# Turned source in halves, a later x store, and an undivided bias shift in a one-core attention and MLP kernel

## The chip, the core and the metric

The kernel runs on one core of a Trainium2 chip. The metric is the time of one execution on the device, in microseconds (us). Each engine of the core has its own instruction stream: TensorE (PE; its weight loads are listed apart as PEld), VectorE (DVE), ScalarE (ACT), GpSimd (POOL) and SyncE (SP), which here issues nearly all DMA transfers. They meet only at semaphores, and each runs its own stream in order.

## What is computed

`src` is 16 sequences of 512 rows with 256 columns. The reference, cut to what matters:

```python
def attention(x):                       # 16 heads of 16 columns
    q, k, v = split(x @ qkv_w + qkv_b)
    qf, kf = elu(q) + 1, elu(k) + 1
    kv = einsum('bhnd,bhne->bhde', kf, v);  z = kf.sum(axis=2)      # the state
    y = einsum('bhnd,bhde->bhne', qf, kv) / max(einsum('bhnd,bhd->bhn', qf, z), 1e-6)
    return y @ out_w + out_b
def block(src):
    x = src + attention(layer_norm(src, g1, be1))
    return x + gelu(layer_norm(x, g2, be2) @ w1 + b1) @ w2 + b2
x = norm(src + block(src))
Wq = clip(round(W / (mean(abs(W)) + 1e-5)), -1, 1)                  # for W1 and W2
out = norm(x + relu(x @ Wq1 + b1f) @ Wq2 + b2f)
```

## The kernel before

The work is done in two phases. The attention phase takes the 16 sequences one after the other (`attention_step(i)`, i from 0 to 15, on every engine), and writes x to DRAM (`x_dram`). The MLP phase reads x back and does both MLPs, sequence by sequence, in a loop. Each product is made of float32r parts, a high and a low one (`_h`, `_l`), in three passes.

Within attention step i, TensorE does in this order: four tiles of K and V (into two banks of `pH`, in turn, so tile t waits until `k_tile` of tile t - 2 has emptied its bank), the transposes of `y_sb` (the second half of which `divide(i - 1, 1)` on VectorE has to have written), the Q product, the state (`pO`, L1329), the output projection of sequence i - 1, and the numerators (L1357: first into `pH`, then into `pT`). Below, step i is the time from the start of the numerators into `pT` of step i - 1 to that of step i.

From step 2 on the normalised source of the next sequence is not transposed by TensorE. It goes another way, here called the exchange:

- VectorE turns it in blocks of 32 x 32, in two instructions for the two halves of the columns (`blocks_of`, L256), into `src_blocks`, half of a buffer that held w1 (`w1_raw`, in the profile `w_raw`);
- SP writes it to DRAM (L338), waits until that has landed, and reads it back in four parts (L341) into `src_turned`;
- ScalarE makes the high part (`split_src`, L578), VectorE the low part (`low_src`, L870). Then VectorE adds the residual of sequence i - 1 (L798), makes the denominators and divides the first half of y, and takes K tile 0 of the next step (`k_tile`, L804).

SP has one more transfer before the exchange in each step, the store of x of sequence i - 2 (`store_x`, L354), and one behind it, the load of the source three sequences ahead (L349). `residual(i - 1)` may write `x_sb` only when that store has landed.

`kv_state` on VectorE masks the state: `kvm`, then one small instruction for each half of the columns with the sums (L830), then the two products with `bv_mask`.

`shift_w1` (TensorE, L1395, products of one column) and `shift_b1` (VectorE, L983) prepare the bias of the first MLP. Half of it is done behind the state of step 0 and half ahead of the state of step 1.

No table or planner sets the order: it is the order of the calls in the code.

## Time and profile before

| | us |
|---|---|
| three timed runs, median | 861.57 |
| lowest and highest | 861.57, 861.83 |
| the profiled execution | 861.18 |
| its span, first to last instruction | 859.4 |
| TensorE busy | 849.3 (99%) |
| VectorE busy | 725.4 (84%) |
| ScalarE busy | 526.2 (61%) |
| granted TensorE clock, mean | 0.997 |

The span is 1.8 us shorter than the time of the same execution. TensorE is the engine to watch: its busy time is nearly the whole span, so what counts is the few places at which it waits. Since ends of matmuls are modelled, short waits show better in the rows of the weight loads (PEld) and in how far apart the same instruction starts in two steps. The attention phase ends at about 262 us, the rest is the MLP phase.

### The profile page before, as it was taken

Reading aid. Unit: us, or ns where it says so; the run is one execution under the profiler, and the core shown is the slowest. Engines: PE = TensorE matmul, PEld = TensorE weight load, DVE = VectorE, ACT = ScalarE, POOL = GpSimd, SP = SyncE. Lnnn points to the kernel's source line nnn. Section 1 sums busy time; section 2 is a strip of 40 time slices with the busy share of each in tenths; the row PEclk is TensorE's granted clock in tenths of the full one; section 3 lists DMA queues with packets and bytes.
Section 4 is the critical chain, followed back from the end, with each engine's and each line's share of the span. In section 5 each row is a group of like instructions: output and inputs, shape, how many; then the busy total and the mean of one; then the engine's idle time right before and its main releaser. Section 6 shows DMA issues by size and latency. Waiting matters only on the chain.

```text
span 859.4 us, 17035 instructions
## 1 busy us (share of the span) xinstructions
PE 849.3 (99%) x5853; PEld 736.3 (86%) x5853; DVE 725.4 (84%) x1762; ACT 526.2 (61%) x933; POOL 279.7 (33%) x286
## 2 busy tenths in 40 slices
PE   9999999999999999999999999999999999999997
PEld 7888888888888788988889888888988889888896
DVE  7889899999978798887878878788887878878776
ACT  4667667676665747475574846657475574845724
POOL 1032344533324414324053240424314152240421
PEclk9999999999999999999999999999999999999999
DMA  9224334343412122314222252322323223152201
GB/s 325 81 99 162 134 137 158 118 146 133 172 50 74 50 74 74 123 64 156 76 95 100 70 161 78 103 98 73 134 77 131 97 74 122 49 171 73 74 26 49
DMA packets 45690, 91.56 MB, mean 107 GB/s; under 512 B 4944, under 2 KB 29392, under 8 KB 45648
## 3 DMA queue, kind: packets, MB, share of 16 engines
q1 hardware_dynamic: 45232, 90.20, 30.7%
q10 hardware_dynamic: 416, 0.80, 0.3%
q8 instruction: 26, 0.43, 0.2%
q14 instruction: 16, 0.13, 0.0%
HBM read 52.71 MB, written 38.27 MB: 106 GB/s over the span
## 4 chain that ended last, share of the span: by engine, by line
PE 88%; DVE 5%; DMA 3%; ACT 2%; issue 1%; SPq 0%; POOL 0%; POOLq 0%; DVEq 0%; ACTq 0%
PE pH L1289 33%; PE pO L1440 14%; PE pO L1482 13%; PE pH L1462 13%; PE pO L1445 7%; PE pO L1289 2%; PE pT L1279 2%; PE pH L1357 2%; PE pT L1357 1%; DMA xhat_blocks<-w_raw 1%; DMA w_raw<-xhat_blocks 1%; PE pO L1329 1%; DVE xT_l L870 1%; DVE x_sb L798 1%; DVE uT_l L1192 0%
## 5 line engine op out<-in xcount | busy, mean ns | idle before, releaser
L306 POOL TENSOR_TENSOR rstd<-veps,half 128x4 f32<-128x4 f32 x62 | 74.7, 1204 | 396.0 <-DVE veps L299 394.3
L1440 PE MATMUL pO<-w_hl,hT_h 128*128 128x512 f32 x512 | 132.5, 395 | 0.0
L1066 DVE TENSOR_TENSOR hT_l<-pH,hT_h 128x512 fp32r<-128x512 f32 x128 | 87.0, 690 | 47.7 <-ACT hT_h L687 47.2
L682 ACT ACTIVATE pH<-pH,b1c 128x512 f32<-128x512 f32 x128 | 84.7, 662 | 51.4 <-PE pH L1289 44.1
L1440 PEld LDWEIGHTS pO<-w_hl,hT_h 128*128 128x128 f32 x512 | 91.5, 188 | 17.0
L732 ACT ACTIVATE u_sb<-pH,cols 128x512 f32<-128x512 f32 x128 | 86.9, 690 | 24.1 <-PE pH L1462 24.1
L1192 DVE TENSOR_TENSOR uT_l<-u_sb,uT_h 128x512 fp32r<-128x512 f32 x128 | 88.5, 693 | 6.0 <-ACT uT_h L736 1.8
L699 ACT ACTIVATE x1T_h<-x 128x512 fp32r<-128x512 f32 x28 | 16.2, 624 | 112.8 <-DMA x<-x_blocks 112.8
L1289 PE MATMUL pH<-x1T_h,w_h 128*128 128x512 f32 x256 | 79.3, 391 | 0.2 <-DVE x_sb L798 0.2
L687 ACT ACTIVATE hT_h<-pH 128x512 fp32r<-128x512 f32 x128 | 76.6, 599 | 4.0
L1289 PE MATMUL pH<-x1T_l,w_h 128*128 128x512 f32 x256 | 79.0, 390 | 0.0
L1462 PE MATMUL pH<-x2T_h,fq 128*128 128x512 f32 x256 | 78.7, 391 | 0.2 <-ACT x2T_h L556 0.2
L1289 PE MATMUL pH<-x1T_h,w_l 128*128 128x512 f32 x256 | 78.9, 389 | 0.0
L1462 PE MATMUL pH<-x2T_l,fq 128*128 128x512 f32 x256 | 78.5, 390 | 0.0
L1445 PEld LDWEIGHTS pO<-w_hl,hT_l 128*128 128x128 f32 x512 | 68.0, 188 | 5.6
L1482 PE MATMUL pO<-fq,uT_h 128*128 128x256 f32 (+1 forms) x511 | 69.8, 277 | 0.1
L1445 PE MATMUL pO<-w_hl,hT_l 128*128 128x256 f32 x512 | 68.8, 277 | 0.0
L1482 PE MATMUL pO<-fq,uT_l 128*128 128x256 f32 x496 | 66.3, 276 | 0.0
L1482 PEld LDWEIGHTS pO<-fq,uT_h 128*128 128x128 f32 x511 | 64.6, 188 | 1.7 <-DVE uT_h L1187 0.3
L1482 PEld LDWEIGHTS pO<-fq,uT_l 128*128 128x128 f32 x496 | 60.8, 188 | 0.0
L1462 PEld LDWEIGHTS pH<-x2T_h,fq 128*128 128x128 f32 x256 | 47.5, 188 | 11.3 <-DVE hT_l L1066 0.9
L1289 PEld LDWEIGHTS pH<-x1T_l,w_h 128*128 128x128 f32 x256 | 48.0, 188 | 10.4 <-DVE x1T_l L788 0.4
(171 smaller groups left out, 1834.3 us busy)
## 6 DMA issues: line engine op xcount, KB each, us to landing
x_blocks<-blocks SPq DMA_DIRECT2D x28, 512.0 KB, 2.6
src_sb<-src_dram SPq DMA_DIRECT2D x16, 512.0 KB, 4.3
x_dram<-x_sb SPq DMA_DIRECT2D x16, 512.0 KB, 2.7
x_in<-x_dram SPq DMA_DIRECT2D x16, 512.0 KB, 3.6
r_sb<-src_dram SPq DMA_DIRECT2D x16, 512.0 KB, 3.3
out_dram<-o_sb SPq DMA_DIRECT2D x15, 512.0 KB, 3.3
x<-x_blocks SPq DMA_DIRECT2D x56, 128.0 KB, 2.9
x_turned<-x_blocks SPq DMA_DIRECT2D x56, 128.0 KB, 3.0
```

The costliest lines, as they stand in the source:

```text
L306: nc.gpsimd.tensor_tensor(rstd[n][:], veps[n][:], half4[:], ALU.pow).then_inc(scale_done[n], 1)
L682: nc.scalar.activation(pH[:, m % 4], pH[:, m % 4], ACT.Gelu, bias=b1c[:, m:m + 1]).then_inc(g_done, 1)
L687: nc.scalar.activation(hT[0][:, m], pH[:, m % 4], ACT.Copy).then_inc(hh_done, 1)
L732: nc.scalar.activation(u_sb[:, m], pH[:, m % 4], ACT.Relu, bias=cols[:, COL_FB1 + m:COL_FB1 + m + 1]).then_inc(u_done, 1)
L1066: nc.vector.tensor_tensor(hT[1][:, m], pH[:, m % 4], hT[0][:, m].bitcast(F32), ALU.subtract).then_inc(hl_done, 1)
L1192: nc.vector.tensor_tensor(uT[1][:, m], u_sb[:, m], uT[0][:, m].bitcast(F32), ALU.subtract).then_inc(ul_done, 1)
L1289: mm = nc.tensor.matmul(out_ap, lhs(a, w, c), rhs(a, w, c), start=n == 0 and c == 0, stop=n == 2 and c == chunks - 1)
L1357: mm = nc.tensor.matmul((pQ if t < 2 else pT)[:, t % 2, c * D:c * D + KW], qf[:, c, t * P:(t + 1) * P], kvz[:, c], start=True, stop=True)
L1440: return nc.tensor.matmul(pO[:, t % 2], hT[0][:, m, t * P:(t + 1) * P], w2_hl[:, m], start=m == 0, stop=m == M - 1)
L1445: nc.tensor.matmul(pO[:, t % 2, 0:D], hT[1][:, m, t * P:(t + 1) * P], w2_hl[:, m, 0:D], start=False, stop=False)
L1462: mm = nc.tensor.matmul(pH[:, m % 4], fq1[:, c, m * P:(m + 1) * P], x2T[a][:, c], start=a == 0 and c == 0, stop=a == 1 and c == C - 1)
L1482: return nc.tensor.matmul(bank[:, columns], uT[a][:, m, t * P:(t + 1) * P], fq2[:, m, columns], start=a == 0 and m == 0, stop=a == 1 and m ...
```

## The change

Four things, none of which changes what is computed.

- In steps 2 to 14 VectorE turns the source in two separate calls: the first half stands behind K tile 0, where `divide(i - 1, 1)` stood, and the second behind K tile 1; `divide(i - 1, 1)` comes behind the second half. Signals to SP are given at the second half, as before.
- SP issues the store of x behind the exchange's five transfers, ahead of the source load.
- The sums' columns of the state (`kvz`) are made in one instruction instead of two.
- `shift_w1` is done whole behind the state of step 0, all into one bank, and `shift_b1` whole behind step 0, without its wait for the state.

```diff
@@ sync, attention_step
-                if i >= 2:
-                    store_x(i - 2)
                 if turns:
                     sp.wait_ge(blocks0_done, i + 2 - DIRECT)
                     sp.dma_start(xhat_blocks, src_blocks).then_inc(s_blocks0, 16)
                     sp.wait_ge(s_blocks0, 16 * (i + 2 - DIRECT))
                     for j in range(P // Q):
                         sp.dma_start(*turned_quadrant(src_turned, xhat_blocks, j)).then_inc(s_turned0, 16)
+                if i >= 2:
+                    store_x(i - 2)
@@ vector, kv_state
-                for c in range(C):
-                    nc.vector.tensor_scalar(kvz[:, c, P:KW], mask[:, P:KW], st[:, c, GB:GB + 1], None,
-                                            ALU.mult).then_inc(kvz_done, 1)
+                nc.vector.tensor_tensor(kvz[:, :, P:KW], mask[:, P:KW].rearrange("p (o n) -> p o n", o=1)
+                                        .broadcast_to([P, C, HC]), st[:, :, GB:GB + 1].broadcast_to([P, C, HC]),
+                                        ALU.mult).then_inc(kvz_done, 1)
@@ vector, src_blocks_of and attention_step
-            def src_blocks_of(j):
+            def src_blocks_of(j, c):
...
-                if exists(i, 1):
+                if late:
+                    src_blocks_of(i + 1, 0)
+                elif exists(i, 1):
                     divide(i - 1, 1)
                 k_tile(i, 1)
-                if exists(i, DIRECT - 1) and ahead:
-                    src_blocks_of(i + 1)
+                if late:
+                    src_blocks_of(i + 1, 1)
+                    divide(i - 1, 1)
@@ vector and tensor, the bias shift
-            def shift_b1(half):
+            def shift_b1():
...
-            shift_b1(0)
-            attention_step(1, lambda: scale_w1(0), lambda: scale_w1(1), lambda: shift_b1(1))
+            shift_b1()
+            attention_step(1, lambda: scale_w1(0), lambda: scale_w1(1))
...
-            attention_step(0, behind_state=lambda: shift_w1(0))
+            attention_step(0, behind_state=shift_w1)
             pe.wait_ge(wsplit, 2 * C + 2)
-            attention_step(1, before_state=lambda: shift_w1(1), behind_state=lambda: pe.wait_ge(b1c_done, 1))
-            attention_step(2, before_state=lambda: pe.wait_ge(b1c_done, 2))
+            attention_step(1, behind_state=lambda: pe.wait_ge(b1c_done, 1))
```

VectorE's stream in step 2 (and alike in steps 3 to 14), from the denominators of the second half to K tile 2, before:

```order
L847 RECIPROCAL rden<-den 128x32
L804 TENSOR_TENSOR k1<-pH,row_k1 128x256
L853 TENSOR_TENSOR y_sb<-pT,rden 128x512
L804 TENSOR_TENSOR k1<-pH,row_k1 128x256
L256 STREAM_TRANSPOSE w1_raw<-xhat 128x4x4x32 x2
L804 TENSOR_TENSOR k1<-pH,row_k1 128x256
```

The same place after the change:

```order
L847 RECIPROCAL rden<-den 128x32
L804 TENSOR_TENSOR k1<-pH,row_k1 128x256
L256 STREAM_TRANSPOSE w1_raw<-xhat 128x4x4x32
L804 TENSOR_TENSOR k1<-pH,row_k1 128x256
L256 STREAM_TRANSPOSE w1_raw<-xhat 128x4x4x32
L853 TENSOR_TENSOR y_sb<-pT,rden 128x512
L804 TENSOR_TENSOR k1<-pH,row_k1 128x256
```

The division of y (L853) has moved behind both halves of the turning, and each half stands one instruction earlier than it would undivided.

SP's stream in steps 3 and 4, the difference (before with -, after with +):

```order
 L349 DMA src_sb<-src_dram 128x1024
+L336 DMA xhat_blocks<-w1_raw 128x1024
+L339 DMA w1_raw<-xhat_blocks 32x4x256 x4
 L354 DMA x_dram<-x_sb 128x1024
-L338 DMA xhat_blocks<-w1_raw 128x1024
-L341 DMA w1_raw<-xhat_blocks 32x4x256 x4
```

The write and the four reads of the exchange now stand ahead of the store of x.

TensorE's stream around the state of step 1, before:

```order
L1289 MATMUL pH<-xT_l,wqkv_h 128x512 x2
L1395 MATMUL pO<-cols,w1_raw 128x1 x8
L1329 MATMUL pO<-v_sb,kf 32x34 x32
L1279 MATMUL pT<-ident,xhat 128x128 x8
L1289 MATMUL pO<-wout_h,yT_h 128x256 x2
```

After:

```order
L1293 MATMUL pH<-xT_l,wqkv_h 128x512 x2
L1333 MATMUL pO<-v_sb,kf 32x34 x32
L1283 MATMUL pT<-ident,xhat 128x128 x8
L1293 MATMUL pO<-wout_h,yT_h 128x256 x2
```

The eight products of the bias (sixteen in the profile, which lists each float32 product twice) have left step 1; they stand with the other eight behind the state of step 0.

## Rows read from the trace of the kernel before

**Rows 1.** Waits of PEld, 60 to 260 us: us in total, times, longest.

```profile
PEld pH L1289 <- DVE k L804: 4.4, 9, 0.8
```

**Rows 2.** Busy time by stretch, steps 5, 6, 7, 9, 12 and 13.

```profile
core 0: us, PE busy (x) PEld busy (x) DVE busy (x) ACT busy (x) POOL busy (x), PEclk, DMA share, GB/s
90.04:105.76 15.72, 15.33 (x151) 12.67 (x150) 13.87 (x34) 10.43 (x23) 5.96 (x10) 1.00 0.38 133
105.76:121.47 15.71, 15.34 (x150) 12.65 (x149) 14.66 (x35) 11.21 (x24) 5.95 (x10) 1.00 0.39 136
121.47:136.74 15.27, 14.99 (x150) 12.74 (x149) 14.19 (x35) 10.04 (x22) 6.88 (x10) 1.00 0.41 141
151.52:166.29 14.77, 14.77 (x150) 12.82 (x149) 13.95 (x35) 10.14 (x22) 6.87 (x10) 1.00 0.41 142
195.81:211.56 15.75, 15.38 (x153) 13.01 (x152) 14.97 (x39) 10.80 (x21) 4.69 (x9) 1.00 0.40 140
211.56:226.64 15.08, 15.04 (x150) 12.74 (x149) 14.37 (x36) 8.81 (x17) 5.63 (x9) 1.00 0.49 172
```

**Rows 3.** Chain that ended last, 60 to 260 us: start, us, what.

```profile
80.97 2.58 DMA xhat_blocks<-w_raw
...
84.88 4.47 DMA w_raw<-xhat_blocks
...
96.67 4.22 DMA xhat_blocks<-w_raw
...
102.22 2.84 DMA w_raw<-xhat_blocks
```

**Rows 4.** Timeline of DVE, then of PE, in the undisturbed step 10.

```profile
166.26 0.69 DVE L798 TENSOR_TENSOR x_sb<-pO,src_sb 128x512 f32<-128x512 f32 x1
...
169.63 0.68 DVE L853 TENSOR_TENSOR y_sb<-pT,rden 128x512 f32<-128x512 f32 x1
170.59 0.42 DVE L804 TENSOR_TENSOR k<-pH,row_k 128x256 f32<-128x256 f32 x1 [0.28 <-ACT v_sb L583]
170.94 1.29 DVE L256 STREAM_TRANSPOSE w_raw<-xhat 128x512 f32<-128x512 f32 x2
...
172.72 1.03 PE L1279 MATMUL pT<-ident,y_sb 128*128 128x128 f32 x8
```

**Rows 5.** Timelines of SP (steps 9 and 11) and, last, of ACT (step 9).

```profile
161.88 0.43 SPq L349 DMA_DIRECT2D src_sb<-src_dram  x1
...
190.94 1.75 SPq L341 DMA_DIRECT2D w_raw<-xhat_blocks  x4
...
164.35 1.15 ACT L578 ACTIVATE xT_h<-w_raw 128x512 fp32r<-128x512 f32 x2 [0.20 <-DMA w_raw<-xhat_blocks]
```

**Rows 6.** DMA queues in 86.0:86.5, 97.5:98.0, 163.0:163.4, 187.8:188.1: packets, MB, share.

```profile
q8 instruction: 1, 0.02, 12.6%
...
q8 instruction: 1, 0.02, 11.6%
...
q8 instruction: 1, 0.02, 31.6%
...
q8 instruction: 1, 0.02, 19.4%
```

**Rows 7.** Timelines of PE and, in the last row, of DVE, steps 0 and 1.

```profile
24.66 1.58 PE L1279 MATMUL pT<-ident,xhat 128*128 128x128 f32 x8 [1.07 <-ACT xhat L562]
38.22 1.84 PE L1395 MATMUL pO<-cols,w_raw 128*128 128x1 f32 x16
...
39.98 0.77 PE L1329 MATMUL pO<-v_sb,kf 128*32 128x34 f32 x64
...
45.30 1.09 PE L1357 MATMUL pT<-kvz,qf 128*128 128x136 f32 x8
...
42.88 1.28 DVE L788 TENSOR_TENSOR xT_l<-pT,xT_h 128x512 fp32r<-128x512 f32 x2
```

**Rows 8.** All 16 source loads (L349): from issue to landing.

```profile
DMA to landing us min/median/max: 4.0/4.3/7.5
```

More of the change, by code:

```diff
@@ L250, in last_high, with blocks_of @@
             return (uh_act, m // 2 + 1) if m % 2 == 0 else (uh_done, M * (S - 1) + m // 2 + 1)
-        def blocks_of(source, result):
-            for c in range(C):
+        def blocks_of(source, result, chunks=range(C)):
+            for c in chunks:
                 last = nc.vector.transpose(result.rearrange("p (j c t r) -> p c t j r", c=C, t=T, r=Q)[:, c],
@@ L493, in mlp_step @@
                     if not back:
-                        pool.wait_ge(kvz_done, 2 * C * S)
+                        pool.wait_ge(kvz_done, (C + 1) * S)
                     else:
@@ L828, in kv_state @@
                                         .broadcast_to([P, C, G, GB]), ALU.mult).then_inc(kvm_done, 1)
-                for c in range(C):
-                    nc.vector.tensor_scalar(kvz[:, c, P:KW], mask[:, P:KW], st[:, c, GB:GB + 1], None,
-                                            ALU.mult).then_inc(kvz_done, 1)
+                nc.vector.tensor_tensor(kvz[:, :, P:KW], mask[:, P:KW].rearrange("p (o n) -> p o n", o=1)
+                                        .broadcast_to([P, C, HC]), st[:, :, GB:GB + 1].broadcast_to([P, C, HC]),
+                                        ALU.mult).then_inc(kvz_done, 1)
                 dve.wait_ge(kvm_done, i + 1)
@@ L857, in divide @@
                     ALU.mult).then_inc(y_done, 1)
-            def src_blocks_of(j):
-                dve.wait_ge(xhat_done, T * (j + 1))
-                if exists(j, DIRECT + 1):
-                    dve.wait_ge(s_blocks0, 16 * (j - DIRECT))
-                blocks_of(xhat, src_blocks).then_inc(blocks0_done, 1)
+            def src_blocks_of(j, c):
+                if c == 0:
+                    dve.wait_ge(xhat_done, T * (j + 1))
+                    if exists(j, DIRECT + 1):
+                        dve.wait_ge(s_blocks0, 16 * (j - DIRECT))
+                last = blocks_of(xhat, src_blocks, (c,))
+                if c == C - 1:
+                    last.then_inc(blocks0_done, 1)
             def low_src(j):
@@ L976, in scale_w1 @@
                                         cols[:, COL_G2 + c:COL_G2 + c + 1], None, ALU.mult).then_inc(w1_scaled, 1)
-            def shift_b1(half):
-                dve.wait_ge(b1_mm, half + 1)
-                dve.wait_ge(s_mm, half + 1)
-                part = slice(half * M // 2, (half + 1) * M // 2)
-                nc.vector.tensor_tensor(b1c[:, part], (pS if half else pA)[:, SIDE:SIDE + M][:, part],
-                                        cols[:, COL_B1:COL_B1 + M][:, part], ALU.add).then_inc(b1c_done, 1)
+            def shift_b1():
+                dve.wait_ge(b1_mm, 1)
+                nc.vector.tensor_tensor(b1c[:], pA[:, SIDE:SIDE + M], cols[:, COL_B1:COL_B1 + M],
+                                        ALU.add).then_inc(b1c_done, 1)
             def abs_total():
@@ L1346, in attention_step @@
                     out_projection(i - 1, pA, pKV[:, 0], o_mm)
-                pe.wait_ge(kvz_done, 2 * C * (i + 1))
+                pe.wait_ge(kvz_done, (C + 1) * (i + 1))
                 pe.wait_ge(qf_done, 2 * i + 2)
@@ L1387, in _, with shift_w1 @@
             pe.wait_ge(wsplit, 2 * C)
-            def shift_w1(half):
+            def shift_w1():
                 pe.wait_ge(bq_done, 2 * C)
                 pe.wait_ge(s_w1, 16)
-                for m in range(half * M // 2, (half + 1) * M // 2):
+                for m in range(M):
                     for c in range(C):
-                        mm = nc.tensor.matmul((pS if half else pA)[:, SIDE + m:SIDE + m + 1], w1_raw[:, c, m * P:(m + 1) * P],
+                        mm = nc.tensor.matmul(pA[:, SIDE + m:SIDE + m + 1], w1_raw[:, c, m * P:(m + 1) * P],
                                               cols[:, COL_BE2 + c:COL_BE2 + c + 1], start=c == 0, stop=c == C - 1)
@@ L1402, in abs_over_partitions @@
                 nc.tensor.matmul(pS[:, SIDE:SIDE + 2], ones[:], abs_tot[:], start=True, stop=True).then_inc(thr_mm, 1)
-            attention_step(0, behind_state=lambda: shift_w1(0))
+            attention_step(0, behind_state=shift_w1)
             pe.wait_ge(wsplit, 2 * C + 2)
-            attention_step(1, before_state=lambda: shift_w1(1), behind_state=lambda: pe.wait_ge(b1c_done, 1))
-            attention_step(2, before_state=lambda: pe.wait_ge(b1c_done, 2))
-            for i in range(3, LIMITS):
+            attention_step(1, behind_state=lambda: pe.wait_ge(b1c_done, 1))
+            for i in range(2, LIMITS):
                 attention_step(i)
```

## The prediction

> **What bounds the kernel now.** I read the page first: TensorE is busy for 99% of the span, so the engine rows can't show what is left. The waits of the weight loads come next [rows 1]: nine times in the attention phase a K and V tile waits for `k_tile`, 4.4 us together. Then I cut the phase into steps, from one start of the numerators into `pT` to the next [rows 2]. An undisturbed step (9) takes 14.77 us, all of it TensorE's work. Steps 5, 6, 7, 12 and 13 take 0.95, 0.94, 0.50, 0.98 and 0.31 more: 3.68 us. The MLP phase has TensorE in its chain nearly without a gap and the change hardly touches it, so what can be won lies in these 3.68 us, in a few tenths of step 15 (a wait of the same kind), and in steps 0 and 1.
>
> Why are the long steps long? The chain of waits [rows 3] leads from K tile 0 of one step through the exchange and the work behind it to K tile 0 of the next, without touching TensorE, twice in a row, and the two steps that it holds up take 15.72 and 15.71 [rows 2]: that is its round. In the first its last read took 4.47 from issue to landing against 2.84 in the second; in the second the write took 4.22 against 2.58. With short legs the round is 15.72 - 1.63 = 14.09, just under the 14.77 that TensorE needs. So the exchange has 0.68 to spare, and one leg longer by 1.63 costs 0.95.
>
> The long legs have something in common: a packet of the queue that the profile calls "instruction" starts inside them [rows 6]. One starts between 97.5 and 98.0, and the write issued at 96.67 lands at 100.89 (it holds up step 6). One starts between 187.8 and 188.1, and the write of step 11 is down just before 190.94 [rows 5] (step 12). One starts between 86.0 and 86.5, and the read lands at 89.35 (step 5). The landing comes some 3 us after the packet each time. The packet in 163.0 to 163.4 is as large, but it fell late into the reads of step 9: ScalarE could take them at 164.35 [rows 5], some 1.2 after the packet's start, and step 10 is undisturbed. It seems a leg is caught only if the packet starts well ahead of its usual landing.
>
> **The change part by part.**
>
> Turning in halves. In the undisturbed step [rows 4] the division (L853) runs at 169.63, then VectorE idles 0.28 until ScalarE releases K tile 1 at 170.59, and the two turning instructions start at 170.94. They start about 0.61 apart (1.29 with the tail of the second). The first half takes the place of the division, which is about as long, so K tile 1 starts as before; the second half is ready one instruction earlier. The write's issue moves forward by 0.61 us. The round shortens to 14.09 - 0.61 = 13.48, 1.29 below TensorE's 14.77.
>
> What pays for it: `divide(i - 1, 1)` ends later. It would end near 170.94 + 0.61 + 0.68 = 172.23, and TensorE's transposes of `y_sb` begin at 172.72 [rows 4], their first weight load a little earlier. About 0.4 is left, so I cost it at 0. K tile 2 moves by less than 0.1, in front of an idle stretch of VectorE. If that cover were gone, each 0.1 would cost 13 x 0.1 = 1.3 us.
>
> What the 0.61 gives. If long legs stay as long, each still costs 1.63 - 1.29 = 0.34: three single hits leave 1.0 and the gain is 3.68 - 1.0 = 2.7. But I take the packets to follow the program, and so TensorE's progress, not the exchange (some code has to be fetched as the engines go on; an assumption). The packet in 97.5 to 98.0 starts about 1.4 before the write's usual landing at 99.25. Against TensorE that write moves forward by only some 0.3, since without the stall K tile 1 waits for ScalarE as in rows 4, so it would land about 1.1 after the packet's start, which is the case of step 9. The packet in 187.8 to 188.1 starts 1.6 before the usual landing, and here the whole 0.61 counts: 1.0 to 1.1. The one in 86.0 to 86.5 would start 0.9 before the read's landing. So I expect these hits to miss, if narrowly. Step 7's stall stays in part, 0.3 (VectorE's own chain to the numerators), and of step 13's 0.2 (the thresholds on VectorE). The gain is 3.68 - 0.5 = 3.2, and 0.2 in step 15. Bounds: 0 (the legs end where the packet lets them) and 3.9.
>
> The store of x. The write is no longer issued behind it. With the store issued just ahead a write took 2.58 [rows 3], the shorter of its two durations, so I take 0. In its new place the store is issued where the source load was. It has to land before `residual` starts, at 166.26 in the step of rows 4 and 5. Issued at 161.88 - 0.61 = 161.27 it may take 4.99. The nearest row is the source load, issued from the same place: 4.0 at the least, 4.3 in the median, 7.5 at the longest [rows 8]. Most stores would be in time; one or two that meet a packet would land late, of which VectorE can make up little. I take 0.3 us in all, between 0 and 1.5. The source load goes out 0.4 later and lands perhaps 2 later, many us before its statistics are wanted. SP waits for nothing new: the add on GpSimd that releases the store is done long before the reads are out. In step 13 SP waits for 12 stores before the first load of the MLP phase. That wait now ends later, and the load with it; its data are wanted only behind K tile 3 of step 14, so I cost it at 0.
>
> The Trainium skill, "DMA: Bandwidth & Descriptors", section "Queues, rings and completion order", states that a transfer's semaphore is written only after every earlier write of that DMA engine, across its queues. By that rule the write's signal would also wait for a store ahead of it; the 2.58 of rows 3 shows no such price, whereas the landings behind the packets of rows 6 agree with it.
>
> The sums' columns in one instruction. It saves VectorE about 0.1 per step, on the way to the second Q feature tile, in front of numerators that mostly don't wait. 0, and at most 0.1 in the few steps where they do, which is in the 0.3 and 0.2 above.
>
> The bias shift. In step 1 the products take from 38.22 to 39.98 [rows 7], 1.76 from start to start, and these go. The same 1.76 are added to step 0, ahead of transposes that idle 1.07 for `xhat` [rows 7], so 0.69 stays there. In step 1 the numerators into `pT` would start at 45.30 - 1.76 = 43.54, but need `xT_l`, which ended at 42.88 + 1.28 = 44.16. VectorE loses the wait of `shift_b1` for the state (I take 0.3) and 0.1 of the sums, so `xT_l` ends near 43.76 and costs 0.25 with its signal. Net: 1.76 - 0.69 - 0.25 = 0.8, between 0.3 and 1.2.
>
> **Sum.** 3.2 + 0.2 - 0.3 + 0.8 = 3.9. Against the profiled execution: 861.18 - 3.9 = 857.3. The median of the three runs is 0.39 above that execution, so I say 861.57 - 3.9 = **857.7**. About 0.2% (1.7 us) is what a measurement of this kernel can tell from no change.
>
> **Rivals.**
>
> A. Long legs stay or new ones arise, with their length: three or four hits at 0.34 instead of none. 857.7 + 1.1 = 858.8. For it: the packets don't go away, and the moved transfers may meet others. Against: the offsets above.
>
> B. The change doesn't do what it says where it matters: a leg that meets a packet ends some 3 us after the packet, whenever it was issued. Then steps 5, 6 and 12 keep their stalls, and only the bias, part of step 7 and step 15 are won: 861.57 - 1.3 = 860.3. For it: the landings some 3 us after the packet. Against: step 9's reads, which landed on time with a packet 1.2 before. The rule of the Trainium skill named above would give this time if the signal is always the last write of its engine.
>
> C. The store becomes the late transfer. If it lands 5.2 to 5.3 after its issue in each step, 0.1 to 0.2 a step are given back by `residual`, beyond the slack named in D: 857.7 + 13 x 0.17 = 859.9. For it: the longest source load took 7.5, and the DMA engines are busy with the reads just ahead. Against: the median of 4.3.
>
> D. The same mechanism, stronger, ends on the other side. VectorE has about 0.15 of slack between `residual` and K tile 0. From a landing of 4.99 + 0.15 = 5.14 on each step pays in full; at 5.65 it is 0.5 x 13 = 6.6, and 857.7 - 0.3 + 6.6 = 864.0. The change turns into a loss beyond some 5.6 per store.
>
> E. Nothing is met and the bias hides better: 857.7 - 0.3 - 0.5 - 0.4 = 856.5.
>
> **How the numbers follow.** Forecast 0.47, A 0.17, B 0.13, C 0.10, D 0.05, E 0.08. The range 856.5 to 860.3 takes in the forecast, A, C, E and the bound of B, and leaves out D and the rims. Faster by over 0.2% means below 859.85: forecast, A, E and some of C and B, 0.77. Within 0.2%: 0.18. Slower by over 0.2%: 0.05.
>
> **What would show it.** Right: steps 5, 6 and 12 at 14.8 to 15.1; nearly no weight load waiting for `k_tile`; ScalarE's `xT_h` (L578) rarely waiting for the read; the write issued about 0.6 earlier against K tile 1; the state of step 1 directly behind the Q product; `divide` at 0.4 before the transposes. Wrong: `residual` (L798) idle on the store in many steps (C, D); transposes of `y_sb` with a wait; steps 5, 6 and 12 unchanged (B); all steps longer than 14.77 by the same amount, which I have no mechanism for.

## The result and the profile after

The changed kernel takes 856.9 us in the median of four runs (856.27 to 857.65), beside 861.7 for the kernel before on the same chip (four runs, 861.57 to 863.09). The ratio on record is 0.9938, with a 95% interval of 0.9917 to 0.9959: 5.3 us faster, between 3.5 and 7.2 (the two medians themselves are 4.8 apart). A second comparison, below, gave 0.9941 (0.9926 to 0.9957), 5.1 us. The forecast was a gain of 3.9. Its sign and its order are right; its size is 1.4 too small, and 5.3 below 861.57 is 856.2, just under the range's low end.

The profiled execution of the changed kernel took 857.65, the highest of its four runs, with a span of 855.8. I read it in the same order as the one before.

Where the time went, first as two stretches: from the numerators into `pT` of step 1 to those of step 15, and the rest. Busy time by stretch, the kernel before (stretch, us, busy of each engine, clock, DMA share, GB/s):

```profile
45.30:257.35 212.05, 210.58 (x2084) 179.60 (x2082) 191.50 (x462) 143.97 (x286) 77.66 (x121) 1.00 0.38 133
257.35:859.40 602.05, 595.98 (x3407) 520.03 (x3407) 498.14 (x1198) 358.84 (x604) 196.07 (x148) 1.00 0.27 91
```

The same two stretches of the kernel after:

```profile
45.93:253.87 207.94, 207.42 (x2084) 179.59 (x2083) 190.80 (x449) 144.33 (x287) 75.94 (x122) 1.00 0.39 135
253.87:855.80 601.93, 595.89 (x3407) 519.94 (x3407) 498.38 (x1198) 358.86 (x604) 195.81 (x148) 1.00 0.27 91
```

Steps 2 to 15 take 4.11 us less, the MLP phase the same (0.12 less), and the start is 0.63 later. The steps one by one, which answer to [rows 2] (steps 5, 6, 7, 9, 12, 13 and, new, 15):

```profile
90.69:106.07 15.38, 15.06 (x151) 12.61 (x150) 14.50 (x34) 11.23 (x25) 5.88 (x10) 1.00 0.38 128
106.07:120.67 14.60, 14.60 (x150) 12.74 (x149) 13.85 (x34) 10.02 (x22) 6.24 (x10) 1.00 0.44 156
120.67:135.30 14.63, 14.63 (x150) 12.77 (x149) 13.77 (x34) 10.30 (x23) 6.23 (x10) 1.00 0.44 145
...
149.94:164.57 14.63, 14.63 (x151) 12.78 (x150) 13.78 (x34) 10.31 (x23) 6.24 (x10) 1.00 0.42 146
...
193.83:208.59 14.76, 14.76 (x153) 13.14 (x151) 13.91 (x37) 10.13 (x20) 4.63 (x9) 1.00 0.43 153
208.59:223.46 14.87, 14.87 (x151) 12.69 (x149) 14.17 (x34) 9.14 (x18) 4.98 (x9) 1.00 0.34 120
...
238.06:253.87 15.81, 15.81 (x159) 13.55 (x157) 11.63 (x26) 10.50 (x19) 4.46 (x4) 1.00 0.09 35
```

Step 6 has lost its stall whole (15.71 to 14.60), step 12 nearly (15.75 to 14.76); step 5 kept 0.75 of it, and step 15 went from 16.09 to 15.81. What no step of the forecast said is in step 9: the undisturbed step itself went from 14.77 to 14.63.

The waits of the weight loads, 60 to 260 us, answer to [rows 1] (us in total, times, longest), 4.4 in nine times before:

```profile
PEld pH L1293 <- DVE k L804: 2.5, 5, 0.8
```

The timelines of VectorE and, in the last row, of TensorE, in the undisturbed step 10, answer to [rows 4]:

```profile
167.90 0.70 DVE L256 STREAM_TRANSPOSE w_raw<-xhat 128x512 f32<-128x512 f32 x1
168.86 0.43 DVE L804 TENSOR_TENSOR k<-pH,row_k 128x256 f32<-128x256 f32 x1 [0.26 <-ACT v_sb L583]
169.21 0.70 DVE L256 STREAM_TRANSPOSE w_raw<-xhat 128x512 f32<-128x512 f32 x1
169.83 0.65 DVE L853 TENSOR_TENSOR y_sb<-pT,rden 128x512 f32<-128x512 f32 x1
...
171.02 1.03 PE L1283 MATMUL pT<-ident,y_sb 128*128 128x128 f32 x8
```

This part went as drawn: K tile 1 still waits for ScalarE (0.26 against 0.28), the division ends at 170.48, and 0.54 are left before the transposes of `y_sb`, which don't wait.

The timeline of SP in steps 5 and 11 answers to [rows 5]; the reads are issued when the write has landed:

```profile
96.48 0.32 SPq L336 DMA_DIRECT2D xhat_blocks<-w_raw  x1
100.14 1.27 SPq L339 DMA_DIRECT2D w_raw<-xhat_blocks  x3
...
184.58 0.32 SPq L336 DMA_DIRECT2D xhat_blocks<-w_raw  x1
187.84 1.27 SPq L339 DMA_DIRECT2D w_raw<-xhat_blocks  x3
```

The two writes took 3.6 and 3.2 instead of the 2.6 of an undisturbed one, so packets were met here too. They started inside 97.0 to 97.2 and 184.7 to 184.8 (DMA queues in these stretches: packets, MB, share):

```profile
q8 instruction: 1, 0.02, 28.8%
...
q8 instruction: 1, 0.02, 63.2%
```

The landings at 100.1 and 187.8 come 3.0 us after the packets, as in [rows 6], although one write was issued about 0.6 ahead of its packet and the other at nearly the same moment. The hits did not miss. They cost nothing all the same in this profile. In the second profile of the same program, below, the last read of step 4 took 5.27 and step 5 then 15.97, and the write of step 5 took 4.17 and step 6 then 15.06.

Steps 0 and 1, which answer to [rows 7], timeline of TensorE:

```profile
21.84 4.13 PE L1399 MATMUL pO<-cols,w_raw 128*128 128x1 f32 x30
25.84 1.95 PE L1283 MATMUL pT<-ident,xhat 128*128 128x128 f32 x8
...
40.47 0.77 PE L1333 MATMUL pO<-v_sb,kf 128*32 128x34 f32 x64
...
45.93 1.19 PE L1361 MATMUL pT<-kvz,qf 128*128 128x136 f32 x8
```

The state of step 1 now stands directly behind the Q product, but the numerators of step 1 start at 45.93, later than the 45.30 of before. The windows around the start say why: the granted clock of 24 to 31 us was 0.76 before and was 0.54 here, so more of this stretch ran at the lower of the clock's two levels (1.2 instead of 2.4 GHz). The stretch in the kernel after:

```profile
24.00:31.00 7.00, 7.00 (x36) 7.00 (x37) 4.19 (x12) 3.71 (x8) 1.21 (x2) 0.54 0.23 91
```

The stores of x took from issue to landing (min/median/max), where [rows 8] have the source loads:

```profile
DMA to landing us min/median/max: 2.6/3.7/5.2
```

The median is 3.7, below the 4.99 that `residual` can bear. Two of them took more than that (5.2 and 5.1), and still nobody waited for one in this run.

### The profile page after: what moved, and what is told of

Its sections match the earlier page's. It is cut to its first block, busy times and chain, and to the rows that moved or that the text cites. A ratio compares the mean times of both kernels' runs of the same rounds, so it can differ in the third digit from the quotient of the medians.

```text
span 855.8 us, 17015 instructions
## 1 busy us (share of the span) xinstructions
PE 847.5 (99%) x5853; PEld 737.3 (86%) x5853; DVE 723.5 (85%) x1745; ACT 525.6 (61%) x933; POOL 277.6 (32%) x286
## 4 chain that ended last, share of the span: by engine, by line
PE 89%; DVE 5%; ACT 3%; DMA 2%; issue 1%; POOL 0%; SPq 0%; POOLq 0%; DVEq 0%; ACTq 0%
PE pH L1293 34%; PE pO L1485 13%; PE pH L1465 13%; PE pO L1443 13%; PE pO L1448 6%; PE pO L1293 2%; PE pT L1283 2%; PE pT L1361 2%; PE pH L1361 2%; PE pO L1333 1%; DVE uT_l L1196 1%; DMA w_raw<-xhat_blocks 1%; PE pO L1399 1%; DVE x_sb L798 1%; DVE bn L774 0%
```

## The experiments

Three questions: where the 0.15 of every undisturbed step comes from, which edit keeps the met packets from costing, and what the bias shift is worth. Each edit was first made alone in the kernel before, then taken out of the changed kernel. The table holds all runs; "steps 2 to 15" and the start of the numerators of step 1 are of the profiled execution, the clock is the one granted in 24 to 31 us of it. Medians are to be compared only with that of the kernel before in the same row.

| kernel | median | before | ratio (95%) | numerators, step 1 | clock | steps 2 to 15 |
|---|---|---|---|---|---|---|
| before (the profile ahead) | 861.57 | | | 45.30 | 0.76 | 212.1 |
| sums alone | 861.90 | 862.52 | 0.9990 (0.9977 to 1.0004) | 45.18 | 0.76 | 213.1 |
| halves alone | 860.89 | 862.52 | 0.9979 (0.9967 to 0.9992) | 45.56 | 0.76 | 213.7 |
| store alone | 860.22 | 862.52 | 0.9975 (0.9961 to 0.9989) | 45.04 | 0.76 | 211.1 |
| bias alone | 860.72 | 862.52 | 0.9974 (0.9961 to 0.9988) | 44.27 | 0.76 | 212.3 |
| all but sums | 857.61 | 862.51 | 0.9955 (0.9936 to 0.9973) | 44.80 | 0.76 | 209.1 |
| all but halves | 858.29 | 862.51 | 0.9953 (0.9936 to 0.9970) | 46.01 | 0.55 | 210.1 |
| all but store | 860.07 | 863.48 | 0.9965 (0.9953 to 0.9978) | 44.13 | 0.76 | 211.9 |
| all but bias | 857.25 | 862.51 | 0.9941 (0.9923 to 0.9959) | 45.48 | 0.76 | 207.9 |
| all four | 856.90 | 861.70 | 0.9938 (0.9917 to 0.9959) | 45.93 | 0.54 | 207.9 |
| all four, again | 858.25 | 863.48 | 0.9941 (0.9926 to 0.9957) | 43.17 | 1.00 | 209.6 |
| before, third small instruction | 863.63 | 862.51 | 1.0009 (0.9995 to 1.0022) | 45.78 | 0.76 | 214.0 |
| all four, copies in quarters | 856.67 | 863.48 | 0.9922 (0.9905 to 0.9939) | 44.23 | 0.76 | 207.2 |
| the same, bias divided | 857.72 | 863.48 | 0.9931 (0.9914 to 0.9947) | 45.68 | 0.76 | 208.0 |

Two cautions for the last column. One profile is one execution: the two profiles of the changed kernel differ by 1.7 us in it (207.9 and 209.6). And two of the profiled executions were the slowest of their kernel, "halves alone" with 863.10 (median 860.89) and "all but halves" with 859.96 (median 858.29).

### The sums' columns

The edit alone:

```diff
-                for c in range(C):
-                    nc.vector.tensor_scalar(kvz[:, c, P:KW], mask[:, P:KW], st[:, c, GB:GB + 1], None,
-                                            ALU.mult).then_inc(kvz_done, 1)
+                nc.vector.tensor_tensor(kvz[:, :, P:KW], mask[:, P:KW].rearrange("p (o n) -> p o n", o=1)
+                                        .broadcast_to([P, C, HC]), st[:, :, GB:GB + 1].broadcast_to([P, C, HC]),
+                                        ALU.mult).then_inc(kvz_done, 1)
```

> Only the sums' columns in one instruction. The trace of the changed kernel has undisturbed steps of 14.62 to 14.64 us where the kernel before has 14.77. Theory (VectorE sets the undisturbed step): the numerators wait for the last Q feature tile, and one instruction less ahead of it takes 0.14 us off each undisturbed step; steps 8 to 11 at 14.63, four to six other steps a little shorter, in all 1.0 to 1.6 us: 860.2. Rival (the shorter step comes from the store or the halves): steps 8 to 11 stay at 14.77 and the time at 861.6, as the prediction had it (0).

The median moved by 0.6 us, which the interval does not tell from nothing. In the profiled run step 8 took 14.63, but steps 7 and 9, just as undisturbed, took 14.69 and 14.71. In that run steps 10, 11 and 12 took 15.39, 15.75 and 15.67: the exchange was hit more often than before, and a step that the exchange holds up gains nothing from a shorter way to the numerators. So I took the edit out of the changed kernel, where few steps are held up (the diff is the one above, reversed):

> The kernel after the change, with the sums' columns of the state made in two instructions again (half, store and bias edits kept). Theory (in every undisturbed step the numerators waited some 0.14 us for VectorE, and the merged instruction is what frees them): undisturbed steps go back from 14.62-14.64 to 14.77 us; of the 5.3 us that the whole change gains, 1.6 to 1.8 are lost, so the time is 3.5 to 3.7 us below the kernel before. Rival (another of the edits, the halves or the store, takes the 0.14 out, or the 0.14 is a property of the run): undisturbed steps stay at 14.63 and the gain stays at 5 or more.

Its steps, from the windows of the profiled run (step 9 here; steps 6 to 11 all take 14.75 or 14.76):

```profile
149.13:163.88 14.75, 14.75 (x151) 12.91 (x150) 13.91 (x35) 10.30 (x22) 7.00 (x11) 1.00 0.42 142
```

14.75 instead of 14.62 to 14.64, and a gain of 3.9 us (0.45% of 862.5) instead of 5.3. The intervals of these two gains overlap widely, so what carries the reading is the step, not the median. And the other direction, the kernel before with one more small instruction:

```diff
                                             ALU.mult).then_inc(kvz_done, 1)
+                nc.vector.tensor_scalar(spare_z[:, i], mask[:, P:KW], st[:, 0, GB:GB + 1], None, ALU.mult)
```

> The kernel before, with a third small instruction of the same shape on VectorE behind the two that make the sums' columns of the state, into a spare buffer that nobody reads. Theory (VectorE's chain from the state to the second Q feature tile ends last, ahead of the numerators, in every undisturbed step): each undisturbed step is longer by one such instruction, 14.77 -> 14.85 to 14.92 us, steps 8 to 11 alike, and the time goes up by 0.8 to 2.0 us. Rival (numerators don't wait there, the chain has slack): steps stay at 14.77 and the time within 0.3 us of the kernel before.

Its undisturbed steps 7, 8 and 9 take 14.95, 14.92 and 14.87; the median went up by 1.1 us, with an interval of the ratio that just includes 1. The timelines show the chain. VectorE in the kernel before, step 10, and the last row TensorE's numerators:

```profile
178.36 0.37 DVE L830 TENSOR_SCALAR kvz<-mask,pO 128x8 f32<-128x8 f32 x2
178.63 0.62 DVE L834 SCALAR_TENSOR_TENSOR kvz<-bv_mask,pO,kvm 128x128 f32<-128x128 f32 x2
179.16 0.75 DVE L816 SCALAR_TENSOR_TENSOR qf<-pH,bq_one,eq 128x512 f32<-128x512 f32 x1
...
179.74 0.39 PE L1289 MATMUL pH<-wout_h,yT_l 128*128 128x256 f32 x2
180.06 1.17 PE L1357 MATMUL pH<-kvz,qf 128*128 128x136 f32 x8
```

The same place after the change:

```profile
176.66 0.16 DVE L829 TENSOR_TENSOR kvz<-mask,pO 128x16 f32<-128x16 f32 x1
176.78 0.62 DVE L834 SCALAR_TENSOR_TENSOR kvz<-bv_mask,pO,kvm 128x128 f32<-128x128 f32 x2
177.32 0.74 DVE L816 SCALAR_TENSOR_TENSOR qf<-pH,bq_one,eq 128x512 f32<-128x512 f32 x1
...
175.77 0.39 PE L1293 MATMUL pO<-wout_l,yT_h 128*128 128x256 f32 x2
...
178.04 0.40 PE L1293 MATMUL pH<-wout_h,yT_l 128*128 128x256 f32 x2
178.27 1.10 PE L1361 MATMUL pH<-kvz,qf 128*128 128x136 f32 x8
```

From the small instructions to the products with `bv_mask` it is 0.27 before and 0.12 after; the one instruction saves 0.15. TensorE's last pair of the output projection starts 0.32 ahead of the numerators before, and 0.23 after, which is the pace of those pairs; the row of the numerators itself is 0.07 shorter. Together that is the 0.15. TensorE waited here in every undisturbed step, for less than the waits of the weight loads list.

The 0.15 holds for one of two cases, which the step lengths alone hide. The matmuls of the output projection keep one of two paces, 0.113 or 0.118 us from one to the next, at a granted clock of 1.00 both times. The changed kernel had the faster one in steps 6 to 11 of its first profile and the slower one in its second, TensorE in step 10 there:

```profile
174.25 0.40 PE L1293 MATMUL pO<-wout_l,yT_h 128*128 128x256 f32 x2
...
176.84 1.09 PE L1361 MATMUL pH<-kvz,qf 128*128 128x136 f32 x8
```

From the same pair to the numerators it is 2.59 here and 2.50 above (175.77 to 178.27), and undisturbed steps take 14.69 instead of 14.63. The kernels with two small instructions take 14.75 to 14.79 at either pace, since a slower projection uses up part of the wait. So the one instruction is worth 0.15 of a step at the faster pace and only 0.06 at the slower one, which "all but sums" had as well. What sets the pace no run shows; "sums alone" changed it within one execution (step 8 at the faster one, steps 7 and 9 at the slower).

### The halves and the store

The halves alone are the hunks of `src_blocks_of` and `attention_step` in the diff ahead; in short:

```diff
-                if exists(i, 1):
+                if late:
+                    src_blocks_of(i + 1, 0)
+                elif exists(i, 1):
                     divide(i - 1, 1)
                 k_tile(i, 1)
-                if exists(i, DIRECT - 1) and ahead:
-                    src_blocks_of(i + 1)
+                if late:
+                    src_blocks_of(i + 1, 1)
+                    divide(i - 1, 1)
```

> Only the turning in halves, the store of x in its old place. Theory (room in the exchange): the round of the exchange is 0.6 us shorter, so a read or write that meets an instruction packet costs 0.3 instead of 0.95: steps 5, 6, 7 and 12 together 3.4 us of excess before, about 1 after: 859.2. Undisturbed steps stay at 14.77. Rival (the store has to move too): the excess stays above 2 us and the time above 860.3.

1.8 us (0.21%), less than expected, and the profiled run, the slowest of twelve, has no gain in steps 2 to 15. Both are what the rival has (excess above 2 us, time above 860.3). Its step 12 took 16.57, with both legs of the exchange long (in its chain the write that holds up step 12 takes 4.14 and the last read 4.09).

The store alone:

```diff
-                if i >= 2:
-                    store_x(i - 2)
                 if turns:
...
                         sp.dma_start(*turned_quadrant(src_turned, xhat_blocks, j)).then_inc(s_turned0, 16)
+                if i >= 2:
+                    store_x(i - 2)
```

> Only the store of x behind the exchange. Theory: the store ahead cost the write nothing unless an instruction packet met both, so little changes: 861.6 to 860.8, with the store landing 3.6 to 3.9 us after its issue and VectorE's residual never waiting for it. Rival (the moved store alone removes the long steps): step 6 or 7 falls by 0.5 or more and the time is below 860.5.

2.2 us (0.25%) less than the kernel before on its chip, which is what the rival has. Then each taken out of the changed kernel. Without the halves (the first diff reversed):

> The kernel after the change, with the source turned undivided behind K tile 1 and the division ahead of it, as before (store, sums and bias edits kept). Theory (the exchange had 0.7 us to spare and the halves give it 0.6 more, which is what keeps a leg that meets an instruction packet from holding up K tile 0): undisturbed steps at 14.63, but two or three steps with such a leg take 15.4 to 15.7 again; 1.3 to 2.5 us of the gain of 5.3 are lost. Rival (the store's new place alone frees the exchange): no step of 5 to 13 above 15.1 and at most 0.5 us lost.

The gain is 4.1 us (0.47%) instead of 5.1 to 5.3: 1.0 to 1.3 us are lost, the lower rim of what I expected or less, within overlapping intervals, and not in the way that I expected. Steps 5 and 6 take 15.15 and 14.64. What is long is step 3 (15.22), step 9 (15.25) and step 15 (16.81), and VectorE waits for something new (waits of DVE, 60 to 260 us):

```profile
DVE x_sb L798 <- DMA x_dram<-x_sb: 2.4, 4, 0.8
```

This is rival C, the store that becomes the late transfer. Chain of the same kernel around step 15:

```profile
234.77 5.76 DMA x_dram<-x_sb
...
240.62 1.29 DVE x_sb L798 x2
```

The store alone shows it too (1.7 us in four waits), the changed kernel in no step of its two profiles. Issued 0.6 earlier, thanks to the halves, the stores land in time. Without the store's new place (the second diff reversed):

> The kernel after the change, with the store of x issued ahead of the exchange again (halves, sums and bias kept). Theory (as predicted: the write is no faster without the store ahead of it, so the store's place is worth nothing in itself, and only decides which leg meets a packet): undisturbed steps at 14.63, long steps within 0.5 us of the changed kernel's in sum, time within 0.5 us of it. Rival (SP's issue of the store, 0.4 us or so, delays the write and eats into the exchange's room): the writes land 0.3 to 0.5 later against K tile 1, hits cost more, and 1 to 2 us of the gain of 5.3 are lost.

0.0035 of 863.48 is 3.0 won, instead of 5.1 for the changed kernel on the same chip: some 2 us are lost (1.8 by the medians, 860.07 and 858.25). Steps 6, 7, 11 and 12 take 15.73, 15.68, 15.44 and 15.83. The timeline of SP in steps 6 and 11 of this kernel:

```profile
109.22 0.36 SPq L354 DMA_DIRECT2D x_dram<-x_sb  x1
110.28 0.32 SPq L338 DMA_DIRECT2D xhat_blocks<-w_raw  x1
115.03 1.28 SPq L341 DMA_DIRECT2D w_raw<-xhat_blocks  x3
...
184.31 0.36 SPq L354 DMA_DIRECT2D x_dram<-x_sb  x1
185.37 0.32 SPq L338 DMA_DIRECT2D xhat_blocks<-w_raw  x1
190.16 1.27 SPq L341 DMA_DIRECT2D w_raw<-xhat_blocks  x3
```

DMA queues of this kernel in 110.7:111.0 and 185.8:185.9:

```profile
q8 instruction: 1, 0.02, 20.0%
...
q8 instruction: 1, 0.02, 58.0%
```

Each of these two writes is down 4.2 us after the packet, not 3.0 to 3.7 as in the two profiles of the changed kernel. The packet delays the store (in both cases it lands 3.0 after the packet), and the write comes 1.2 behind that. The third write that met a packet here, in step 5, landed 3.0 after it: its packet came 2.8 after the store's issue, which had all but landed. Undisturbed writes also take 2.9 instead of 2.6 where the store was issued just 1.05 ahead (all 13 writes of this kernel, min/median/max):

```profile
DMA to landing us min/median/max: 2.6/2.9/4.8
```

That is one and the same rule. In the six kernels with the store ahead, twenty writes landed 1.18 to 1.24 us behind the store, quiet ones and hit ones alike, and no write landed closer to it. A quiet store takes 2.69; issued 1.65 ahead of the write, it is down 1.04 into the write's 2.58, and the 1.2 costs nothing; issued 1.05 ahead, it makes the write end at 2.85.

The kernel before has the hit case once: a packet starts within 111.3 to 111.5, while the store of that step is under way, and the write issued behind it took 3.37, 1.21 behind the store. It stands ahead of step 7, 0.50 too long in [rows 2], which I had put down in part to VectorE's own chain. No run isolates it.

### The bias shift

```diff
-            def shift_w1(half):
+            def shift_w1():
...
-                for m in range(half * M // 2, (half + 1) * M // 2):
+                for m in range(M):
...
-            attention_step(0, behind_state=lambda: shift_w1(0))
+            attention_step(0, behind_state=shift_w1)
...
-            attention_step(1, before_state=lambda: shift_w1(1), behind_state=lambda: pe.wait_ge(b1c_done, 1))
+            attention_step(1, behind_state=lambda: pe.wait_ge(b1c_done, 1))
```

> Only the undivided bias shift. In the changed kernel's trace the numerators of step 1 start 0.74 us later than before, not earlier. Theory (TensorE's slow stretch gets longer): the granted clock falls to half around 25 us and the longer stream of one-column products ahead of step 1 spends more time in it; the slow stretch is over 3.4 us and the time 862.0 to 862.4. Rival (the prediction's sum): step 1 ends earlier and the time is 860.8.

The rival won: 2.2 us (0.26%, between 1.0 and 3.4). That is more than the 0.8 of the prediction's sum, and more than its profile explains: the clock of 24 to 31 us is the 0.76 of before, the numerators start at 44.27, 1.0 earlier, and steps 2 to 15 take as long as before. The stretch:

```profile
24.00:31.00 7.00, 7.00 (x42) 6.74 (x42) 4.59 (x16) 3.48 (x7) 1.21 (x2) 0.76 0.18 70
```

Reversed, in the changed kernel:

> The kernel after the change, with the bias shift divided over steps 0 and 1 again (halves, store and sums kept). Theory (the whole shift in step 0 hides where TensorE idles for the normalised source; the longer half-clock stretch in the profiled run of the changed kernel is a property of that run): the numerators of step 1 start 0.8 to 1.0 us later than with the shift undivided at the same half-clock stretch, and 0.8 to 1.0 us of the gain of 5.3 are lost. Rival (the undivided shift brings the half-clock stretch of 6.8 us instead of 3.4 with it, and pays 1.7 us for it in every run): this kernel is as fast or faster than the one after the change, a gain of 5.3 us or more.

The medians give neither: the ratio of 0.9941 is that of the changed kernel. The traces do. At a clock of 0.76 the numerators of step 1 start between 45.04 and 45.78 in the seven kernels with the divided shift (mean 45.4), and between 44.13 and 44.80 in the four with the undivided one (mean 44.4). The changed kernel once more:

> The changed kernel itself once more, on the chip of the two below. Undisturbed steps 14.62-14.64. Theory (the length of the half-clock stretch near 25 us, 3.4 or 6.8 us, is a property of the run and the longer one costs about 1.1 us by the start of step 1's numerators): single runs lie in two groups some 1.1 us apart, and where the profiled run has the 3.4 us stretch, step 1's numerators start at 44.8 instead of 45.9. Rival (the stretch belongs to this program): 6.8 again, 45.9.

This time there was no slow stretch at all (clock 1.00) and the numerators started at 43.17.

So at clocks of 1.00 and 0.54 the same program starts them at 43.2 and 45.9, and its relatives with the undivided shift at 44.4 in the mean at 0.76; the stretch is no fixed property of it. The single runs were 856.63, 857.44, 857.71, 858.78, 858.88 and 859.02, the three highest at a mean clock of 0.994 over the span, the others at 0.996 to 0.999. They leave a gap of 1.1 us in the middle, as the theory of two groups has it, but six runs are too few to decide. The longer stretch stands in two of seven profiles with the undivided shift and in none of seven with the divided one. The single runs on record point the same way: a mean clock of 0.995 or less stands in 14 of 54 runs with the undivided shift and in 14 of 129 with the divided one, the kernel before among them. The mean covers the whole span and not the stretch alone, so this is a sign and no proof.

### A kernel beyond the change

Steps 3 and 4 took about 15.0 in all kernels so far, 0.4 over the floor. ScalarE makes the high parts of w1 and w2 in them in two instructions of 1.9 us each, ahead of the high part of the turned source. In quarters, placed into the wait of ScalarE for the fourth K and V tile:

```diff
+            def high_piece(k):
+                size = C * F // 4
+                part = slice(k % 4 * size, (k % 4 + 1) * size)
+                rows = slice(k % 4 * M // 4, (k % 4 + 1) * M // 4)
...
-                kv_part(i)
+                kv_part(i, (lambda: high_piece(i - 2)) if 2 <= i < 10 else None)
...
-            attention_step(2, high_w1)
-            attention_step(3, high_w2)
+            attention_step(2)
+            attention_step(3)
```

> The changed kernel, with ScalarE's two long copies of the first MLP's weights (1.9 us each, ahead of the high part of the turned source in steps 2 and 3 of ScalarE's stream) cut into eight quarters, one in each of steps 2 to 9, between the V tiles 2 and 3 where ScalarE idles for 0.9 us. Theory (the two copies are what holds steps 3 and 4 at 15.0 us): both go to 14.63, the time is 0.7 to 0.8 us below the changed kernel's. Rivals: the quarters delay V tile 3 and with it the state, and each of steps 3 to 10 gets 0.1 longer (time the same); or the 15.0 comes from the exchange's own start-up, and nothing moves.

Steps 3 and 4, from the windows of the profiled run:

```profile
59.02:73.63 14.61, 14.61 (x150) 12.77 (x149) 13.70 (x33) 9.95 (x20) 4.99 (x9) 1.00 0.43 145
73.63:88.28 14.65, 14.65 (x150) 12.77 (x149) 13.19 (x32) 10.63 (x24) 5.88 (x10) 1.00 0.42 145
```

Both at the floor, and no other of steps 3 to 10 got longer by more than 0.05 for it, as a quarter (ScalarE, step 3) fits in front of the V tile:

```profile
64.69 0.62 ACT L646 ACTIVATE w_h<-w_scaled 128x512 fp32r<-128x512 f32 x1
65.64 0.39 ACT L583 ACTIVATE v_sb<-pH 128x256 f32<-128x256 f32 x1 [0.33 <-PE pH L1297]
```

The median is 1.6 us below that of the changed kernel on the same chip, of which the two steps account for 0.7. The two intervals (0.9905 to 0.9939 and 0.9926 to 0.9957) overlap, so that it beats the kernel before is shown, and that it beats the changed one rests on the two steps. Its step 15 took 16.06, because one store landed late, 5.35 after its issue, the same thing as above.

With the bias shift divided:

> As the kernel with the copies in quarters, and with the bias shift divided over steps 0 and 1 as before. Steps 3 and 4 at 14.63 by the same theory. If the undivided shift gains 0.6 us at the same half-clock stretch but meets the longer stretch more often, this one is within 0.4 us of the kernel with the copies in quarters; if it gains with no such price, this one is 0.6 to 0.9 us slower.

1.05 us slower in the median, a little above the rim. The intervals overlap (0.9914 to 0.9947 here), so it speaks for the undivided shift only weakly. "All but bias", with the gain of the changed kernel, speaks against it as much.

## Which step of the forecast failed, and what held

**The sums' columns, costed at 0, are the term that was missed.** The step of the prediction that failed reads "numerators that mostly don't wait". They waited for VectorE in every undisturbed step, and the one instruction saves 0.15 in each at the faster pace of the output projection and 0.06 at the slower. Over steps 2 to 15 that is 1.1 us in the traces (209.1 without it, 207.9 with it, both single profiles) and 1.2 to 1.4 by the ratios, whose intervals overlap; so the wait is shown, and its size over the kernel is known only roughly. The kernel without this edit gained 3.9, which is the forecast's number. I called 14.77 "all of it TensorE's work" since the busy time of that step is 14.77. That figure hides short waits: the ends of matmuls are modelled, and the row of the numerators in the kernel before simply reads 1.17 instead of 1.10.

**The sum of steps 2 to 15.** Forecast 3.2 + 0.2 - 0.3 = 3.1. Measured 4.1 in the first profile of the changed kernel, 2.4 in its second, and 3.0 in the kernel without the sums' edit (212.1 - 209.1). The total was about right; how it was made up was not, in three places, so that the sum came out is in part luck.

**The packets.** I assumed that they follow TensorE's progress and that the hits would "miss, if narrowly". They did not miss. Packets stood in the writes of steps 5 and 11 and in the last read of step 4, and these legs ended 3.0 to 3.3 us after the packet. That is the law of rival B. What B had wrong is its price: with more than 1 us of room a write that lands 1.0 or 0.6 late no longer reaches K tile 0. Only the last read ahead of step 5 did (4.69 from issue to landing against some 2.9), 1.8 late and so beyond the room; it left 15.38 there. The law has a limit, too. A packet that comes late in a leg mostly costs little: the write of step 10, issued at 169.93 with a packet at 172.7, took 2.97. For reads the line is not sharp. With the packet 1.7 to 1.8 after the issue, the last read landed 1.2 behind it in step 9 of the kernel before and 2.6 behind it in step 4 of "all but store". The rule of the Trainium skill ("DMA: Bandwidth & Descriptors", "Queues, rings and completion order") that I set beside this, that a signal is written behind every earlier write of its DMA engine, allows for the landings behind packets and for the 1.2 between store and write. It gives neither of the two times, nor the price.

**The store, costed at 0 to gain and 0.3 to lose.** "With the store issued just ahead a write took 2.58" was right for a quiet stretch with the store issued 1.65 ahead. It said nothing on what happens when a packet delays the store: the write then lands 1.2 behind the store, 4.2 instead of 3.0 behind the packet. Taking the store out from ahead of the write is worth some 2 us of the 5.3, the largest single part.

**The halves.** Their mechanism (write issued 0.6 earlier, division still in time) stands in the timeline. Their worth, 1.0 to 1.3 us when taken out, came in part from another side in the profile: they let the moved store land before `residual`. Alone, with the store still ahead of the write, they gained about half of the 3.4 that I gave them. Whether the two edits need each other is not shown: alone they gained 1.8 and 2.2, together some 3, as far as "all but sums" tells in steps 2 to 15.

**Rivals C and D** were real mechanisms: without the halves `residual` waited four times, 2.4 us in 60 to 260. With the halves it did not, but in step 15 of one kernel it did once, for 0.2. The point of decision, 4.99 + 0.15, was placed well.

**The bias shift.** Forecast 0.8, measured 1.0 at the same clock. What I had left out is that the stretch in which I put the products is one in which TensorE may run at its lower clock level. In the profiled run of the changed kernel that stretch was longer and took the gain back, 45.93 instead of 44.4. In the medians the edit is worth between nothing and 2 us.

**Adding up:** 1.0 (bias, at equal clock) + 3.0 + 1.1 = 5.1, beside the 5.3 and 5.1 of the two comparisons. The terms come from single profiles, so the match is closer than they deserve. The range's low end had no room for the missed term: case E took another 0.5 for the exchange and 0.4 for the bias, but every bound on the sums' columns was 0 to 0.1 in a few steps.

**Still open:** what sets the time of the instruction packets. The one in step 5 started 7.5 to 8.0 after the step's start before the change (90.04) and 6.3 to 6.5 after it now (90.69), so they keep no fixed distance from TensorE's step. Whether they follow the program in another way was not tried, nor why the single edits show the exchange hit more often in some profiles than in others, nor what sets the pace of the output projection.

## What to carry to other kernels

When an engine is busy for all of a step, look for short waits in the distance between the starts of its last instruction before a dependency and the first behind it, and compare that distance with the pace of the same instructions elsewhere: 0.1 us there is paid in every undisturbed pass of the loop, and costed at nothing it was what this forecast lacked. Put nothing ahead of a transfer on the critical round that can go behind it, even if it costs nothing in a quiet stretch, and then look for the deadline of the transfer that was moved. Where one edit makes room and another needs it, take each out of the whole as well as trying each alone: alone they gave 1.8 and 2.2 us here, and out of the whole 1.0 to 1.3 and about 2, and the waits for the moved store showed only where the halves were missing. Profile the whole more than once: two profiles of one program differed by 1.7 us over the same steps.

## What the runs showed of the hardware

- A write that meets an instruction packet lands 3.0 to 3.7 us after the packet's start, whether it was issued at nearly the same time or up to 1.8 us ahead (first profile of the changed kernel, nearly the same time and 0.6 ahead: packets inside 184.7 to 184.8 and 97.0 to 97.2, landings 187.8 and 100.1; 1.8 ahead in step 5 of "all but store": 3.0; second profile of the changed kernel: 3.5 to 3.7). A packet that started 2.8 after the issue cost a write 0.4 (step 10, 2.97 instead of 2.6).
- A write issued behind a store of the same queue landed at least 1.2 us behind the store in all six kernels that have it there (1.18 to 1.24 in twenty writes). Where a packet delayed the store, that made 4.2 us from packet to landing in "all but store" (packets inside 110.7 to 111.0 and 185.8 to 185.9, landings 115.0 and 190.1) and 3.5 to 4.9 in the others. In quiet stretches a store issued 1.05 ahead made the write take 2.9 instead of 2.6; issued 1.65 ahead, nothing.
- The stretch near 25 us in which TensorE runs at the lower of its two clock levels differs between runs of one program: the granted clock of 24 to 31 us was 0.54 in one profile and 1.00 in another, worth 2.8 us by the start of step 1's numerators (45.93 and 43.17).
- At a granted clock of 1.00 the matmuls of 256 columns of the output projection followed each other at 0.113 us in one profile of the changed kernel and at 0.118 in the other.
- One tensor_tensor over 16 columns with a broadcast operand took 0.16, one tensor_scalar over 8 columns 0.23 (0.37 for two, which overlap). The merged form released the next instruction 0.15 earlier.
